# Rotating queries and keys by permuting transfers, and handing row maxima and weight halves to other engines

## What was changed

The rotated twin is no longer projected from permuted weight columns. VectorE multiplies the one projection with cos and with a permuted sin, and four transfers per chunk of 512 tokens move every second partition of the second product to its place in `swapped`, which GpSimd then adds. The row maxima are scaled and split by GpSimd as columns, turned by a VectorE transpose in blocks of 32, and carried by four transfers. The weights, 192 columns instead of 320, are scaled and rounded by ScalarE and their low half taken by GpSimd. `MAX_AT` goes from 2 to 1. On SP, the maximum rows of a unit stand in its step 2, behind a `swap` that falls in the same step.

```diff
-WCOLS = 5 * DH
+WCOLS = 3 * DH
-MAX_AT = 2
+MAX_AT = 1
-PROJ_AT = (0, 3, 7, 9)
-ROT_AT = (1, 5, 8, 11)
+PROJ_AT = (0, 2, 6, 8)
+ADD_AT = (3, 5, 9, 11)
...
-    if s == MAX_AT and not (last and U + 1 >= UNITS):
-        out.append(("turn_max", U + 1))
...
@@ sync
+            def swap(c, consumed):
+
+                sp.wait_ge(aux_free, consumed)
+                for h in range(2):
+                    for odd in range(2):
+                        to, of = h * DH + (1 - odd) * DH // 2, h * DH + odd
+                        sp.dma_start(swapped[to:to + DH // 2, c % 2, :], turn2[of:h * DH + DH:2, c % 2, :]).then_inc(swap_done[c % 2], DMA)
...
-                sp.wait_ge(aux_free, consumed)
-                for part in range(2):
-                    sp.dma_start(qm2[a][DH + part:DH + part + 1, qc * QC:(qc + 1) * QC]
-                                 .rearrange("o (t q) -> o t q", t=QT),
-                                 max_r[:, U % 2, part, :]).then_inc(max_rows, DMA)
+                sp.wait_ge(max_turned, U + 1 + UNITS * g)
+                rows = qm2[a][DH:DH + 2, qc * QC:(qc + 1) * QC].rearrange("o (t b q) -> o t b q", t=QT, b=4)
+                for b in range(4):
+                    sp.dma_start(rows[:, :, b, :], max_r[32 * b:32 * b + 2 * QT, U % 2, :]).then_inc(max_rows, DMA)
...
                 for s in range(STEPS):
                     for it in items(U, s, last):
                         k += 1
-                        if it[0] == "turn_max":
-                            max_row(it[1], k + AP * g)
+                        if it[0] == "proj":
+                            swap(it[1], k)
+                    if s == MAX_AT + 1 and not (last and U + 1 >= UNITS):
+                        max_row(U + 1, g)
@@ tensor
-                elif kind == "turn_max":
-                    U = it[1]
-                    pe.wait_ge(max_ready, U + 1 + UNITS * g)
-                    last = mm(dst[0:QT, 0:P], max_n[:, U % 2, :], eye_sb[:], start=True, stop=True)
-                elif kind in ("proj", "rot"):
+                elif kind == "proj":
...
-                    pe.wait_ge(max_rows, 2 * DMA * (U + 1) + 2 * DMA * UNITS * g)
...
                 mm(dst, km1[a][:, kt], qm1[a][:, q], start=True, stop=False)
+                if L % STEPS == 0 and i == 1:
+                    pe.wait_ge(max_rows, 4 * DMA * (U + 1) + 4 * DMA * UNITS * g)
                 last = mm(dst, km2[a][0:DH + 2, kt], qm2[a][0:DH + 2, q], start=False, stop=True)
@@ scalar
+            def high_weights(hn):
+                act.wait_ge(w_loaded, DMA * (hn + 1))
+                act.wait_ge(v_high, NV * hn)
+                nc.scalar.activation(w_in[:], w_in[:], ACT.Identity, scale=wmax[:, 3:4]).then_inc(w_scaled, 1)
+                act.wait_ge(w_scaled, hn)
+                nc.scalar.activation(w_hi[:], w_in[:], ACT.Copy).then_inc(w_high, 1)
...
+                    if sl == SPLIT_AT and not last:
+                        high_weights(U // NQ + 2 + 2 * g)
@@ vector
                     V.scalar_tensor_tensor(out=turn1[:, c % 2, :], in0=src, scalar=rope_scale[:, 0:1],
-                                           in1=cos_sb[:, c * 512:(c + 1) * 512], op0=ALU.mult, op1=ALU.mult).then_inc(aux_free, 1)
-                elif kind == "rot":
-                    c = it[1]
+                                           in1=cos_sb[:, c * 512:(c + 1) * 512], op0=ALU.mult, op1=ALU.mult)
                     V.scalar_tensor_tensor(out=turn2[:, c % 2, :], in0=src, scalar=rope_scale[:, 0:1],
                                            in1=sin_sb[:, c * 512:(c + 1) * 512], op0=ALU.mult, op1=ALU.mult).then_inc(aux_free, 1)
...
+            def turn_max(U, g):
+                dve.wait_ge(max_low, U + 1 + UNITS * g)
+                if not (isinstance(g, int) and U + UNITS * g < 2):
+                    dve.wait_ge(max_rows, 4 * DMA * (U - 1) + 4 * DMA * UNITS * g)
+                V.transpose(max_r[:, U % 2, :], max_h[:, U % 2, :]).then_inc(max_turned, 1)
...
+                        if n == 0 and s == MAX_AT + 1 and not (last and U + 1 >= UNITS):
+                            turn_max(U + 1, g)
...
-                    if sl == SPLIT_AT and not last:
-                        split_weights(hn + 1)
@@ gpsimd
+            def low_weights(hn):
+                pool.wait_ge(w_high, hn + 1)
+                G.tensor_tensor(w_lo[:], w_in[:], w_hi[:], ALU.subtract).then_inc(w_split, 1)
+
+            def split_max(U, g):
+                pool.wait_ge(max_ready, U + 1 + UNITS * g)
+                high, low = max_h[:, U % 2, 0:QT], max_h[:, U % 2, QT:2 * QT]
+                G.tensor_scalar(max_s[:, U % 2, :], max_n[:, U % 2, :], 1 / MAX_UNIT, None, ALU.mult).then_inc(max_scaled, 1)
+                pool.wait_ge(max_scaled, U + 1 + UNITS * g)
+                G.tensor_copy(high, max_s[:, U % 2, :]).then_inc(max_high, 1)
+                pool.wait_ge(max_high, U + 1 + UNITS * g)
+                G.tensor_tensor(low, max_s[:, U % 2, :], high, ALU.subtract).then_inc(max_low, 1)
...
-                    if prep and sl - 1 in ROT_AT:
-                        rope_add(ROT_AT.index(sl - 1), hn, rot_k)
-                    if prep and sl - 3 in ROT_AT:
-                        low_part(ROT_AT.index(sl - 3), hn)
+                    if prep and sl in ADD_AT:
+                        rope_add(ADD_AT.index(sl), hn)
+                    if prep and sl - 2 in ADD_AT:
+                        low_part(ADD_AT.index(sl - 2), hn)
+                    if s == MAX_AT and not (last and U + 1 >= UNITS):
+                        split_max(U + 1, g)
+                    if sl == SPLIT_AT + 1 and not last:
+                        low_weights(hn + 1)
```

More of the change, by code:

```diff
@@ L87, in items @@
         out += [("max", M, i // KC, i % KC) for i in (2 * m, 2 * m + 1)]
-    if s == MAX_AT and not (last and U + 1 >= UNITS):
-        out.append(("turn_max", U + 1))
     if not (last and a == 1):
-        for kind, steps in (("proj", PROJ_AT), ("rot", ROT_AT), ("v", V_AT)):
+        for kind, steps in (("proj", PROJ_AT), ("v", V_AT)):
             if sl in steps:
@@ L98, in items @@
     return out
-THIRD = {"v": 2, "turn_max": 5, "proj": 3, "rot": 4, "turn_o": 3, "out_proj": 4}
+THIRD = {"v": 2, "proj": 3, "turn_o": 3, "out_proj": 4}
 def head_items():
-    return [(k, c) for c in range(4) for k in ("proj", "rot")] + [("v", i) for i in range(len(V_AT))]
+    return [("proj", c) for c in range(4)] + [("v", i) for i in range(len(V_AT))]
 def max_items(U):
     return [("max", U, i // KC, i % KC) for i in range(QT * KC)]
-PRE = head_items() + max_items(0) + [("turn_max", 0)] + max_items(1)[:2 * (STEPS - MAX_AT)]
-FIRST = PRE.index(("turn_max", 0)) + 4
-AP = sum(len(items(U, s, False)) for U in range(1, UNITS + 1) for s in range(STEPS))
+PRE = head_items() + max_items(0) + max_items(1)[:2 * (STEPS - MAX_AT)]
+FIRST = PRE.index(("max", 1, 0, 0)) + 3
 def program(nc, x, w_head, wqkv_all, wf, bf, four, cos, sin, w_out, b_out, rw, rb, w1, b1, w2, b2, sb2,
@@ L204, in program @@
         max_n = sb("max_n", [P, 2, QT], F32)
-        max_r = sb("max_r", [QT, 2, 2, P], F16)
+        max_s = sb("max_s", [P, 2, QT], F32)
+        max_h = sb("max_h", [P, 2, 32], F16)
+        max_r = sb("max_r", [P, 2, 32], F16)
         o_raw = sb("o_raw", [P, 2, QT, OW], F32)
@@ L245, in program @@
         v_high = sem("v_high")
+        swap_done = [sem("swap_even"), sem("swap_odd")]
         rope_a, rope_sum, hi_done, lo_done = sem("rope_a"), sem("rope_sum"), sem("hi_done"), sem("lo_done")
-        moved_max, moved_rest = sem("moved_max"), sem("moved_rest")
-        max_ready, max_high, max_rows = sem("max_ready"), sem("max_high"), sem("max_rows")
+        moved_max, moved_rest = [sem(f"moved_max{i}") for i in range(3)], sem("moved_rest")
+        max_ready, max_scaled, max_high, max_low = sem("max_ready"), sem("max_scaled"), sem("max_high"), sem("max_low")
+        max_turned, max_rows = sem("max_turned"), sem("max_rows")
         s_ready = sem("s_ready")
@@ L257, in program, with ring @@
         out_v = out[0].rearrange("(t p) d -> p t d", p=P)
+        def ring(k):
+            return k % 3
         def aux_bank(k):
-            return ps_a[:, (k + 1) % 3 if k >= 8 else k % 2, :]
+            return ps_a[:, ring(k) if k >= 4 else k % 2, :]
         def aux_before(k):
-            return k - 2 if k >= 10 else k - 1
+            if k < 7:
+                return k - 1 if k < 4 else k
+            return k - 2
         block = ctx.enter_context(nc.Block())
@@ L289, in _, with move @@
             sp.dma_start(w_in[:], w_head[0]).then_inc(w_loaded, DMA)
-            sp.wait_ge(gate_done, 4)
-            def move(first, end, a, chunks):
+            def move(part, first, end, a, chunks):
                 sp.wait_ge(lo_done, chunks + end)
@@ L298, in move, with max_row @@
                                      (km1[a][0:DH, c], qk_hi, DH), (km1[a][DH:P, c], qk_hi, DH)):
[L299 removed]
+                    sp.dma_start(dst, src[p0:p0 + DH, c]).then_inc(moved_max[part], DMA)
```

(101 more changed lines are left out.)

42 lines of the change are left out of this document (15 added, 27 removed).

## The computation

```python
xn = layernorm(x)                                  # x: 2048 tokens x 128
q, k, v = split(xn @ w_qkv.T, 3)                   # 16 heads of 64
q = q * cos + rotate_half(q) * sin + fenc          # fenc = fourier @ w_fproj.T + b_fproj
k = k * cos + rotate_half(k) * sin + fenc
# rotate_half(x) = concatenate((-x[..., 1::2], x[..., ::2]))
attn = softmax(q @ k.T * 64 ** -0.5)               # 2048 x 2048 for each head
s = (attn @ v) @ w_out.T + b_out
g = silu(moe(xn) + shared_mlp(xn))                 # 64 experts of 32, top 8, and 2 shared of 256
return x + s * g
```

## Baseline

| | of the profiled execution |
|---|---|
| its own time, its span | 1465.97 us, 1464.1 us |
| busy: TensorE, VectorE, ScalarE, GpSimd | 1404.3, 1307.6, 1152.2, 1107.1 us (96, 89, 79, 76%) |
| chain that ended last: TensorE, VectorE | 84%, 10% |
| L387, matmul that turns the maxima, x128 | 277 ns mean |
| L860 and L864, VectorE, products with cos and sin, x64 each | 742 ns mean each |
| L852 and L854, VectorE, halves of the turned maxima, x64 each | 269 and 278 ns mean |
| L834 and L836, VectorE, halves of the weights, x16 each | 785 and 1316 ns mean |
| L1066 and L1068, GpSimd, sums of the rotation, x60 each | 1272 and 1268 ns mean |
| L1075, GpSimd, low half of the probabilities, x640 | 1159 ns mean |
| transfers of 64 KB into `qm` and `km`, from issue to landing | 2.1 us median |

### Its profile

The page is one execution under the profiler, slowest core; times in us unless marked ns, Lnnn a source line. Parts: engine busy times, 40 slices in busy tenths (PEclk is TensorE's granted clock), DMA queues, the critical chain, the costliest instruction groups (busy, mean ns, idle before and its releaser), DMA issues.

```text
span 1464.1 us, 42177 instructions
## 1 busy us (share of the span) xinstructions
PE 1404.3 (96%) x17712; PEld 915.9 (63%) x17712; DVE 1307.6 (89%) x2323; ACT 1152.2 (79%) x1784; POOL 1107.1 (76%) x978
## 2 busy tenths in 40 slices
PE   7879978999999999999999999999999999999997
PEld 5658734666666666666666666666666666666665
DVE  6859888999999999999999999999999999999894
ACT  3724416988888888988898889888988888888985
POOL 2657644978787868797888778787978787868766
PEclk9989978999999999999999999999999999999998
DMA  6000020202020202010111102020202020201100
GB/s 245 5 0 1 1 48 2 50 2 50 2 52 2 50 2 46 8 42 9 27 26 24 28 4 49 2 49 2 52 2 49 2 51 2 49 2 43 35 2 30
DMA packets 33614, 42.19 MB, mean 29 GB/s; under 512 B 6865, under 2 KB 25969, under 8 KB 32625
## 3 DMA queue, kind: packets, MB, share of 16 engines
q1 hardware_dynamic: 33424, 39.50, 11.1%
HBM read 13.14 MB, written 1.05 MB: 10 GB/s over the span
## 4 chain that ended last, share of the span: by engine, by line
PE 84%; DVE 10%; issue 2%; SPq 1%; ACT 1%; DMA 1%; POOL 1%; DVEq 0%
PE ps_s L547 14%; PE ps_a L383 14%; PE ps_s L548 14%; PE ps_o L571 8%; PE ps_o L574 8%; PE ps_o L573 8%; DVE max_p L845 3%; PE ps_a L365 2%; PE ps_a L367 2%; PE ps_a L366 2%; PE ps_a L406 2%; DVE w_lo L836 1%; PE ps_a L387 1%; PE ps_h L365 1%; PE ps_h L367 1%
## 5 line engine op out<-in xcount | busy, mean ns | idle before, releaser
L1075 POOL TENSOR_TENSOR pl<-pf,ph 128x512 f16<-128x512 f32 x640 | 733.1, 1159 | 258.1 <-ACT pf L712 253.3
L845 DVE TENSOR_REDUCE max_p<-ps_a 128x1 f32<-128x512 f32 x1024 | 695.2, 687 | 70.8 <-PE ps_a L383 44.6
L704 ACT ACTIVATE ph<-ps_s 128x1024 f16<-128x1024 f32 x512 | 526.2, 1028 | 141.8 <-PE ps_s L548 137.1
L571 PE MATMUL ps_o<-v,ph 128*128 128x65 f16 x4096 | 455.4, 192 | 0.6 <-POOL pl L1075 0.5
L573 PE MATMUL ps_o<-v,ph 128*128 128x64 f16 x4096 | 455.4, 193 | 0.0
L574 PE MATMUL ps_o<-v,pl 128*128 128x65 f16 x4096 | 453.9, 192 | 0.0
L571 PEld LDWEIGHTS ps_o<-v,ph 128*128 128x128 f16 x4096 | 380.4, 97 | 89.8 <-issue 14.0
L573 PEld LDWEIGHTS ps_o<-v,ph 128*128 128x128 f16 x4096 | 376.8, 96 | 76.1 <-issue 0.2
L547 PE MATMUL ps_s<-qm,km 128*128 128x512 f16 x1024 | 388.3, 379 | 12.8 <-DVE pl L952 11.5
L383 PE MATMUL ps_a<-km,qm 128*128 128x512 f16 x1024 | 391.9, 385 | 4.9 <-DMA km<-qk_hi 4.9
L548 PE MATMUL ps_s<-qm,km 66*128 66x512 f16 x1024 | 390.4, 381 | 0.0
(11 more groups left out here) (148 smaller groups left out, 1562.3 us busy)
## 6 DMA issues: line engine op xcount, KB each, us to landing
qm<-qk_hi SPq DMA_DIRECT2D x30, 128.0 KB, 2.4
km<-qk_hi SPq DMA_DIRECT2D x30, 128.0 KB, 2.4
qm<-qk_hi SPq DMA_DIRECT2D x60, 64.0 KB, 2.1
km<-qk_hi SPq DMA_DIRECT2D x60, 64.0 KB, 2.1
w_sb<-w SPq DMA_DIRECT2D x2, 1280.0 KB, 7.2
w_in<-w_head SPq DMA_DIRECT2D x16, 160.0 KB, 2.5
qm<-max_r SPq DMA_DIRECT2D x128, 1.0 KB
qm<-qk_lo SPq DMA_DIRECT2D x15, 128.0 KB, 2.4
```

The source lines that it names most:

```text
L571: mm(dst[:, 0:OW], ph[:, L % 4, c], v_sb[a][:, kt, 0:OW], start=(kt == 0 and qt == 0), stop=False, skip_group_check=True)
L704: nc.scalar.activation(ph[:, L % 4, :].rearrange("p (i q) -> p i q", i=2), ps_s[:, L % 2, :, :], ACT.Exp, scale=SCALE)\
L845: V.tensor_reduce(max_p[:, U % 2, qt, kc:kc + 1], src, AX.X, ALU.max).then_inc(aux_free, 1)
L1075: G.tensor_tensor(pl[:, L % 4, c], pf[:, n % PF, :], ph[:, L % 4, c], ALU.subtract).then_inc(pl_pool, 1)
```

## A guess before measuring

The prediction took TensorE to bound the attention part, with VectorE close behind. From 1466 us it took 60 us for removed work and added 50 us for new waits, giving about 1455 us, range 1420 to 1488.

## On the chip

Run time went up by 2.4%.

The changed kernel took 1503.86 us (median of 4 runs, 1492.46 to 1504.88), against 1466.09 us before in the same comparison: 1.024 times as long, 95% interval 1.0188 to 1.0292. The forecast was 1455 us, within 1420 to 1488. Three of the four runs took 1503.1 to 1504.9 us at a granted TensorE clock of 0.952 to 0.958 over the whole launch; the fourth had 0.968 and took 1492.5 us.

The account below looks back on a forecast made before the run.

Parts of the forecast that it names:

- The wait behind the swap: Step 2 of a head's first unit: maxima transfers queue on SP behind a swap; new wait 3.4 us a head, 51 us.
- Together about 60 us could go: Attention part: total expected to go through work taken off TensorE (38 and some 15 us) and VectorE (8 us).
- the projections: Four rotated projections in each of 15 heads leave TensorE, 60 x 0.64 = 38 us.
- the turns: About 63 turning matmuls of at most 0.28 us leave TensorE, some 15 us.
- The weight halves: VectorE loses this work, 2.1 us a head, where TensorE idled 0.76 us in 20; counted as 8 us.
- The split on GpSimd: Second unit: a 2.54 us rotation sum precedes the maxima's split; VectorE's transpose waits perhaps 1 us a head, roughly repaid.
- The slower case that was named: Swap wait and crowded GpSimd (steps 9 to 11) add, 5 us a head: about 1482 us; chance of slower 0.33.

## Looking back

### Why the prediction was wrong

**Main cause.** The kernel became slower because the four small transfers that carry the row maxima stand behind four swap transfers on the one issuing queue, in one step of each head. With the order of these two groups on the queue reversed, and nothing else, the kernel took 1443.1 us instead of 1503.9, less than the 1466 us of before. Of the 60.7 us, about 33.6 us are time in which TensorE had nothing to multiply, and about 27.2 us are its clock: after 13 of the 15 waits in the heads TensorE ran at 1.2 GHz for 3 to 6 us. With the same wait filled by matmuls that change nothing, the granted clock stayed at 1.00 and the kernel took 1476.7 us. The forecast was 1466 - 60 + 50; measured were, roughly, 1466 - 25 for the work taken away, + 34 for the wait and + 27 for the clock. So it failed in two steps, the gain and the clock, and its price for the wait was too high by 16 us, which hid a part of the error.

**The wait behind the swap: right.** The forecast laid the maxima 10.4 us after the start of the step, the scores at 7.0 us, and put a wait of 3.4 us a head, 51 us in all. The trace has 48.2 us in 16 waits, the longest 4.0 us, at that matmul and for that transfer. In the time it weighed 33.6 us, since other waits take its place when it goes: with the better order TensorE waits for VectorE's low halves and rotation products for 24.2 + 4.2 = 28.4 us, against 18.7 us for the low halves in the changed kernel. The forecast said that part would overlap, but counted 50 us nonetheless.

**The clock after the wait: missing.** The sum held only the length of the wait, as if TensorE went on afterwards as fast as before. This added 27.2 us, but did not turn the sign alone: with the waits filled and the clock at 1.00 the kernel still took 1.0061 times as long as before (1.0041 to 1.0080). The heads of before could not show the price, since their clock was 1.00 and TensorE's longest wait between 230 and 1420 us was 1.1 us. A hint stood ahead of them: from 221.65 to 241.77 us, where TensorE was busy for only 16.03 us, the clock of before was 0.79. In the changed kernel TensorE stood still for 3.13 us in one such wait, and its score matmuls then started 0.43 us apart instead of 0.22. The Trainium skill, on its page "TensorE: Matmul & The Clock Gate", section "HAM oscillation — how this bites in real kernels", describes loops in which a wait for a transfer puts the clock back to its lower level each time round. The runs agree for 13 of the 15 waits in the heads; for two, after 3.12 and 2.66 us, the clock did not fall.

**"Together about 60 us could go": too much by 35.** This is the largest error of the sum: it counted what TensorE loses as time that the kernel gains. TensorE did lose the work: with the transfers in the better order it was busy for 1355.2 us, 49 us less than before, where 53 us were forecast (38 for the projections, 15 for the turns). But the kernel gained only 24.7 us, since TensorE's idle time grew from 59.8 to 85.5 us. The forecast itself had VectorE fall only to 28 us in the first twelve steps, against 27 for TensorE, and then summed what TensorE lost. In the twelve steps of a head that held the four rotated projections VectorE keeps both products, and these steps took 29.93 us against 29.94 us before: nothing was gained there. The gain comes from a head's other twenty steps, 45.10 us against 46.88 us. VectorE's work fell to 27.4 us in the twelve steps, as forecast, but was no floor that they reached: it also waits for GpSimd in them, 12.2 us in 13 waits for the low parts of q and k. With the product with sin cut to an eighth of its columns, the twelve steps took 28.67 us and the kernel 1427.0 us, so VectorE's work does hold them, though not alone. The weight halves (8 us forecast) and the turning matmuls (15 us) were not measured alone.

**The split on GpSimd: a small term.** About 1 us a head was forecast for VectorE's transpose waiting on it in the second unit. The trace has 24.1 us of such waits in 40, the longest 1.1 us; 10.6 us of them are in second units, 0.7 us a head, so the size was right. They did not carry the slowdown: with 20.2 us of them still there, the kernel with the better order was faster than before.

**The slower case that was named** put 1482 us on waits that add instead of overlapping, 5 us a head. It had the right place, and came nearer by luck: it kept the gain of 60 us and left out the clock, and its 75 us for waits stand against 33.6 us measured.

### What to carry to other kernels

On a queue that issues in program order, a small transfer that the bottleneck engine is about to need belongs ahead of a large group with later use, even in the same step: here that order alone was worth 60.7 us of 1503.9. Once a TensorE that has hardly idled is made to wait, look at its granted clock in the stretch after the wait as well; here that added 27.2 us to the 33.6 of the wait itself. And work taken from the busiest engine pays only where it is also the slowest: read it by stretches of the same steps, and where a second engine is within a microsecond or two of it, expect the stretch to stay: here TensorE lost four projections in twelve steps, with VectorE at 28.3 of 29.9 us, and the twelve steps stayed at 29.9 us.

### What the hardware showed unexpectedly

Filling an idle TensorE with useless matmuls made the kernel faster by 27.2 us. The fall of the clock lasted longer than the wait: in one wait of the changed kernel TensorE had been idle for 3.13 us and resumed at 652.56 us, and its matmuls were still 0.41 us apart at 655.99 us. Shorter waits close together went with a lower clock as well. In one head of the kernel whose row transfers are issued ahead of the swap:

```profile
785.44 0.39 PE L399 MATMUL ps_a<-km,qm 128*128 128x512 f16 x1 [1.34 <-DVE turn L877]
786.64 0.39 PE L558 MATMUL ps_s<-qm,km 128*128 128x512 f16 x1 [0.81 <-DVE pl L972]
...
786.00:788.00 2.00, 1.36 (x10) 0.74 (x11) 2.00 (x4) 0.56 (x1) 2.00 (x3) 0.74 0.41 91
788.00:791.00 3.00, 3.00 (x28) 1.79 (x26) 2.17 (x4) 1.45 (x3) 2.29 (x3) 0.60 0.14 32
```

The granted clock is 0.74 and 0.60 there. The same happened in one other head, after waits of 0.75 and 0.81 us. These two heads took 31.5 and 30.9 us for their first twelve steps. Heads alternate between a longer and a shorter time there; the five other shorter ones took 28.4 to 28.9 us.

A small transfer costs the issuing queue as much as a large one: the 0.5 KB row transfers took 608 ns each to issue (median) and the 64 KB swaps 594 ns. So splitting the rows from two transfers into four more than doubled their time on the queue, from 2 x 573 ns to 2.67 us, however little they carry.
